# First weights loaded one after another, Q and latent tiles over four PSUM banks, half of the first norm's copies on ScalarE, first key tiles inside the Q tiles

## What was changed

1. The four small loads go out on ScalarE's queue. `wkv` is issued when `wq[0]` has landed, `wq[1]` when `wkv` has. A sixth cast batch goes ahead of attention, and the batches start at other Q tiles.
2. Q and latent tiles share banks 0, 1, 4, 5 in turn, so a tile waits for the fourth tile before it; `q_t` and `q_copy` come two tiles late instead of one.
3. The half of each `ln1T` copy that reads bank 7 goes to ScalarE.
4. Six key tiles instead of four start ahead of attention, at other steps, and from Q tile 57 on two of the four key steps of a tile stand between the halves of its 16 matmuls.
5. The last two Q transposes move into attention steps 0 and 1; the first scores no longer wait for the whole of `qT`.

```diff
-        return -27 + 5 * i          # i < 4: first step of key tile i
+        return (-26, -22, -18, -14, -6, -2)[i]      # i < 6
...
-K_SQ, K_V, K_RED, K_RS, K_NORM, K_TR = 1, 3, 4, 5, 8, 11
+K_SQ, K_V, K_RED, K_RS = 1, 2, 3, 4
+def k_norm(i): return kb_of(i) + (6 if i < 6 else 8)
+def k_tr(i):   return kb_of(i) + (8 if i < 6 else 11)
...
+TILES = []
+for _n in range(64):
+    TILES.append(("q", _n))
+    if _n < 32 and _n % 8 == 3:
+        TILES += [("l", _n // 8 * 4 + _d) for _d in range(4)]
+TPOS = {x: m for m, x in enumerate(TILES)}
+QBANK = [(0, 1, 4, 5)[TPOS["q", n] % 4] for n in range(64)]
+LBANK = [(0, 1, 4, 5)[TPOS["l", i] % 4] for i in range(16)]
... GpSimd
-            load_halves(wkv, wkv_h, d_kv)
             g.wait_ge(d_sm, 64)
             g.memset(qwc[0:32, :], 1.0).then_inc(s_cst, 1)
-            g.wait_ge(s_ln, 1)
+            g.wait_ge(d_wq[0], 32)
+            load_halves(wkv, wkv_h, d_kv)
+            g.wait_ge(d_kv, 32)
             load_halves(wq[1], wq_h[1], d_wq[1])
-            g.wait_ge(s_Q, 12)
+            g.wait_ge(s_Q, 8)
             cast_batch(0)
+            g.wait_ge(s_Q, 14)
+            cast_batch(1)
             g.wait_ge(s_Q, 20)
-            cast_batch(1)
+            cast_batch(2)
... VectorE
             def ln_copy(c):
-                for p in range(2):
-                    v.wait_ge(s_lT, 2 * c + p + 1)
-                    v.tensor_copy(view(ln1T, c * 2048 + p * 1024, [[1, 1024]]), bankh[6 + p]
-                                  ).then_inc(s_lE, 1)
+                v.wait_ge(s_lT, 2 * c + 1)
+                v.tensor_copy(view(ln1T, c * 2048, [[1, 1024]]), bankh[6]).then_inc(s_lE, 1)
...
+                if n >= QKV0:
+                    key_steps(its_of(n)[0:2])
                 q_post(n)
-                if n >= 1:
-                    q_copy(n - 1)
+                if n >= 2:
+                    q_copy(n - 2)
... ScalarE
+            def ln_copy(c):
+                s.wait_ge(s_lT, 2 * c + 2)
+                s.activation(view(ln1T, c * 2048 + 1024, [[1, 1024]]), bankh[7], AF.Copy
+                             ).then_inc(s_lF, 1)
...
+                if n >= QKV0:
+                    key_part(its_of(n)[0])
+                    key_part(its_of(n)[1])
                 s.wait_ge(s_Q, n + 1)
...
+            s.wait_ge(s_qro, 64)
             for it in range(0, 643):
... TensorE
+            def bank_free(m):
+                if m >= 4:
+                    kind, k = TILES[m - 4]
+                    if kind == "q":
+                        t.wait_ge(s_qn, k + 1)
+                    else:
+                        t.wait_ge(s_latE, k + 1)
...
             for n in range(64):
-                q_mm(n)
+                if n < QKV0:
+                    q_mm(n)
+                else:
+                    q_mm(n, range(0, 8))
+                    key_steps(its_of(n)[0:2])
+                    q_mm(n, range(8, 16))
                 if n in LN_TR:
                     ln_t(LN_TR[n])
-                if n >= 1:
-                    q_t(n - 1)
+                if n >= 2:
+                    q_t(n - 2)
...
-            q_t(63)
-            t.wait_ge(s_qE, 64)
             t.wait_ge(s_ones, 2)
...
                 if it <= LAST:
                     score(it)
+                if it < 2:
+                    q_t(62 + it)
```

More of the change, by code:

```diff
@@ L66, in kb_of @@
 def kb_of(i):
-    if i < 4:
-        return -27 + 5 * i
+    if i < 6:
+        return (-26, -22, -18, -14, -6, -2)[i]
     if i < 8:
-        return -5 + 5 * (i - 4)
+        return 4 + 5 * (i - 6)
     if i < 16:
@@ L76, with k_norm, k_tr, its_of @@
 KB = {kb_of(i): i for i in range(64)}
-K_SQ, K_V, K_RED, K_RS, K_NORM, K_TR = 1, 3, 4, 5, 8, 11
+K_SQ, K_V, K_RED, K_RS = 1, 2, 3, 4
+def k_norm(i):
+    return kb_of(i) + (6 if i < 6 else 8)
+def k_tr(i):
+    return kb_of(i) + (8 if i < 6 else 11)
+NORM_AT = {k_norm(i): i for i in range(64)}
 IT0 = -28
 QKV0 = 57
-TSEQ = sorted([(kb_of(i) + K_TR, 0, i) for i in range(64)] +
+def its_of(n):
+    return range(IT0 + 4 * (n - QKV0), IT0 + 4 * (n - QKV0) + 4)
+TSEQ = sorted([(k_tr(i), 0, i) for i in range(64)] +
               [(UNIT_END[u] + 6, 1, u) for u in range(64)])
@@ L189, in build_nc @@
     ktokb = [sb(f"ktokb{i}", [4, 128], BF16, R34 + 49152 + 1024 * i) for i in range(4)]
-    ktok = [ktoka[i % 2] if i < 5 else ktokb[i % 4] for i in range(64)]
-    KFREE = [None if i < 2 or 5 <= i < 9 else i - 2 if i < 5 else i - 4 for i in range(64)]
+    ktok = [ktoka[i % 2] if i < 6 else ktokb[i % 4] for i in range(64)]
+    KFREE = [None if i < 2 or 6 <= i < 10 else i - 2 if i < 6 else i - 4 for i in range(64)]
     ksq = sb("ksq", [4, 128], F32, Z + 9216)
@@ L267, in build_nc @@
         s_lE = sem("s_lE")
+        s_lF = sem("s_lF")
         s_m2 = sem("s_m2")
@@ L315, in sync_prog @@
             sy.dma_start(out=xa[0], in_=x_h[0:128, :]).then_inc(d_xa[0], 16)
[L316 to L321, removed]
             for c in range(1, 16):
@@ L420, in gpsimd_prog @@
             load_halves(wq[1], wq_h[3], d_wq[3])
-            cast_batch(2)
-            g.wait_ge(s_Q, 40)
+            g.wait_ge(s_Q, 34)
             cast_batch(3)
+            g.wait_ge(s_Q, 41)
+            cast_batch(4)
             g.wait_ge(s_Q, QEND[2] + 1)
             load_cast(wv, wv_h, d_wv)
-            cast_batch(4)
+            g.wait_ge(s_Q, 51)
+            cast_batch(5)
             g.wait_ge(s_Q, 57)
@@ L449, in gpsimd_prog @@
                 key_part(it)
-                if it % 48 == 20 and 5 + it // 48 < 16:
-                    cast_batch(5 + it // 48)
+                if it % 46 == 20 and 6 + it // 46 < 16:
+                    cast_batch(6 + it // 46)
                 if it == 518:
@@ L555, in q_post @@
                     v.wait_ge(s_qT, n - 1)
-                v.tensor_tensor(qn[n % 2], view(bank[n % 2], 0, [[128, 4], [1, 128]]),
+                v.tensor_tensor(qn[n % 2], view(bank[QBANK[n]], 0, [[128, 4], [1, 128]]),
                                 view(qr[n % 2], 0, [[1, 4], [0, 128]]), OP.mult).then_inc(s_qn, 1)
@@ L584, in key_part @@
                     v.tensor_reduce(kss[i % 2], ksq, axis=AX, op=OP.add).then_inc(s_kred, 1)
-                if it - K_NORM in KB:
-                    i = KB[it - K_NORM]
+                if it in NORM_AT:
+                    i = NORM_AT[it]
                     v.wait_ge(s_krs, i + 1)
@@ L606, in out_copy, with key_steps @@
                               ).then_inc(s_TE, 1)
+            def key_steps(its):
+                for it in its:
+                    key_part(it)
+                    for kind, i in TAT.get(it, []):
+                        key_copy(i)
             v.wait_ge(s_cst, 2)
@@ L619, in vector_prog @@
                 if n >= QKV0:
[L620 to L624, removed]
+                    key_steps(its_of(n)[2:4])
             def av_out(u):
@@ L630, in av_out @@
                     v.wait_ge(s_T, TIDX[1, u - 2] + 1)
+                else:
+                    v.wait_ge(s_qT, 64)
                 v.wait_ge(s_av, UNIT_END[u] + 1)
@@ L641, in vector_prog @@
             for it in range(0, 644):
+                if it < 2:
+                    q_copy(62 + it)
                 if 1 <= it <= 640 and diag_of(it - 1) >= 0:
@@ L717, in scalar_prog @@
         def scalar_prog(s):
+            s.dma_start(out=qwc, in_=qw_h).then_inc(d_sm, 16)
+            s.dma_start(out=kwc, in_=kw_h).then_inc(d_sm, 16)
+            s.dma_start(out=qwb, in_=bass.AP(qwr_h.tensor, 0, [[0, 128], [1, 128]])
+                        ).then_inc(d_sm, 16)
+            s.dma_start(out=kwb, in_=bass.AP(kwr_h.tensor, 0, [[0, 128], [1, 128]])
+                        ).then_inc(d_sm, 16)
             s.wait_ge(s_ang, 1)
@@ L737, in scalar_prog @@
             s.activation(nb, bnd, AF.Sqrt, scale=128.0).then_inc(s_bsq, 1)
-            for c in range(1, 3):
-                root(c + 1)
-                apply(c)
+            root(2)
+            apply(1)
+            ln_copy(0)
+            root(3)
+            apply(2)
+            ln_copy(1)
             apply(3)
+            ln_copy(2)
+            ln_copy(3)
             def key_part(it):
@@ L759, in scalar_prog @@
                         s.wait_ge(s_lat, i + 1)
-                        s.activation(latT[:, dl, tb * 512:tb * 512 + 512], bank[4 + i % 2], AF.Copy
+                        s.activation(latT[:, dl, tb * 512:tb * 512 + 512], bank[LBANK[i]], AF.Copy
                                      ).then_inc(s_latE, 1)
+                if n >= QKV0:
+                    key_part(its_of(n)[0])
+                    key_part(its_of(n)[1])
                 s.wait_ge(s_Q, n + 1)
@@ L765, in scalar_prog @@
                 for hh in range(4):
-                    a = s.activation(sqj[:, hh, :], bank[n % 2][:, hh * 128:(hh + 1) * 128], AF.Square,
+                    a = s.activation(sqj[:, hh, :], bank[QBANK[n]][:, hh * 128:(hh + 1) * 128], AF.Square,
                                      accum_out=qss[n % 2][:, hh:hh + 1])
```

(40 more changed lines are left out.)

## The program it belongs to

```python
def layer(x):
    h = layernorm(x)
    q = rope(rmsnorm((h @ wq).reshape(b, s, 16, 128)))      # wq 2048 x 2048
    latent = h @ w_kv_down                                  # 2048 x 512
    v = (latent @ wv).reshape(b, s, 16, 128)
    k = concat([rope(latent @ w_k_rope), latent @ w_k_nope])  # 64 + 64 per head
    k = rmsnorm(k)
    a = causal_softmax(q @ k.T / sqrt(128)) @ v
    x = x + a @ wo                                          # 2048 x 2048
    h = layernorm(x) @ W1.T                                 # 2048 x 8192
    a = gelu(clip(round(h / 0.1)) * 0.1)
    return x + a @ W2.T                                     # 8192 x 2048
```

## The kernel as it stood

| | us |
|---|---|
| median of 3 runs (lowest to highest) | 3022.8 (3022.43 to 3437.7) |
| the profiled execution, own time | 3023.18 |
| its span on the slowest core | 3021.6 |
| TensorE matmul busy (15104 instructions) | 2799.5, 93% |
| VectorE busy | 1008.6, 33% |
| ScalarE busy | 747.8, 25% |
| GpSimd busy | 228.2, 8% |

### Its profile

One profiled execution on the slowest core, in us unless ns is written; L12 is line 12 of the kernel. 1 busy time (PEld: TensorE's weight loads), 2 busy tenths in 40 slices (PEclk: granted clock), 3 DMA queues, 4 the chain that ended last, 5 costly groups with the idle time before them and its releaser, 6 DMA issues.

```text
span 3021.6 us, 43570 instructions; the slowest of 8 cores (3013.9 to 3021.6 us)
## 1 busy us (share of the span) xinstructions
PE 2799.5 (93%) x15104; PEld 1359.5 (45%) x15104; DVE 1008.6 (33%) x2486; ACT 747.8 (25%) x1624; POOL 228.2 (8%) x369
## 2 busy tenths in 40 slices
PE   3779976888888999999999999999999999999999
PEld 1334433545555544444444444444444444444444
DVE  4443546676764344433100233100233000333000
ACT  2332324777678411111000111000111000111000
POOL 0000113444341000000000000000000000000000
PEclk9999998999999999999999999999999999999999
DMA  8366983989889643554676544666545666545663
GB/s 197 84 105 86 124 105 43 99 99 112 99 99 153 157 151 140 174 154 154 176 193 184 166 152 152 181 195 181 166 152 164 181 181 181 167 153 167 179 186 103
DMA packets 109841, 445.47 MB, mean 147 GB/s; under 512 B 13632, under 2 KB 13888, under 8 KB 101440
## 3 DMA queue, kind: packets, MB, share of 16 engines
q1 hardware_dynamic: 90432, 335.72, 36.6%
q0 software_dynamic: 9984, 90.19, 24.7%
q10 hardware_dynamic: 9216, 16.78, 2.3%
HBM read 499.25 MB, written 100.66 MB: 199 GB/s over the span
## 4 chain that ended last, share of the span: by engine, by line
PE 78%; DVE 6%; ACT 6%; issue 4%; POOL 2%; DVEq 2%; DMA 1%; ACTq 0%; SPq 0%; POOLq 0%
PE b L1049 29%; PE b L1021 29%; PE b L974 7%; PE b L843 4%; ACT pt L783 3%; PE b L931 2%; ACT sqj L766 1%; PE b L948 1%; PE b L878 1%; PE b L829 1%; DMA xa<-x 1%; PE b L867 1%; DVE bn L495 1%; DVE qn L556 1%; DVE rt L464 1%
## 5 line engine op out<-in xcount | busy, mean ns | idle before, releaser
L1049 PE MATMUL b<-wr,act 128*128 128x512 bf16 x4096 | 884.7, 379 | 0.0
L1021 PE MATMUL b<-qT,wr 128*128 128x512 bf16 x4032 | 870.9, 379 | 0.0
L1049 PEld LDWEIGHTS b<-wr,act 128*128 128x128 bf16 x4096 | 400.8, 98 | 483.3
L1021 PEld LDWEIGHTS b<-qT,wr 128*128 128x128 bf16 x4032 | 394.5, 98 | 475.5
L800 ACT ACTIVATE act<-t 128x512 bf16<-128x512 f32 x256 | 161.2, 630 | 1382.8 <-DVE t L695 1382.8
L783 ACT ACTIVATE pt<-b,nb 128x512 bf16<-128x512 f32 (+3 forms) x640 | 372.0, 621 | 109.5 <-PE b L931 101.7
L690 DVE TENSOR_SCALAR t<-b 128x512 f32<-128x512 f32 x256 | 177.0, 691 | 555.0 <-PE b L1021 555.0
L712 DVE TENSOR_TENSOR xr<-b,xr 128x512 f32<-128x512 f32 x64 | 44.3, 691 | 838.1 <-PE b L1049 838.1
L931 PE MATMUL b<-qT,kT 128*128 128x512 bf16 (+3 forms) x640 | 223.3, 351 | 41.0 <-ACT pt L783 30.3
L843 PE MATMUL b<-wq,ln1T 128*128 128x512 bf16 x1024 | 244.3, 394 | 0.0
L948 PE MATMUL b<-v,pt 128*128 128x129 bf16 x2176 | 228.6, 222 | 2.2 <-DVE pt L646 1.4
(11 more groups left out here) (119 smaller groups left out, 1475.1 us busy)
## 6 DMA issues: line engine op xcount, KB each, us to landing
wr<-w2b SPq DMA_DIRECT2D x256, 512.0 KB, 4.1
wr<-w1b SPq DMA_DIRECT2D x252, 512.0 KB, 3.9
w1b<-w1p POOLq DMA_DIRECT2D x64, 512.0 KB, 29.8
w2b<-w2p POOLq DMA_DIRECT2D x64, 512.0 KB, 26.1
xa<-x SPq DMA_DIRECT2D x16, 1024.0 KB, 9.6
xd<-x SPq DMA_DIRECT2D x16, 1024.0 KB, 5.5
x2s<-xd SPq DMA_DIRECT2D x16, 1024.0 KB, 4.2
xr<-x2s SPq DMA_DIRECT2D x64, 256.0 KB, 6.5
```

The source lines that it names most:

```text
L1021: mm = t.matmul(bank[4 * (tb % 2) + fc % 4], wt[:, dc * 128:(dc + 1) * 128], qT[:, dc, tb * 512:(tb + 1) * 512], start=(dc == 0), stop=(dc ...
L1049: return t.matmul(bank[b0 + tcl], act[:, col, tcl * 128:(tcl + 1) * 128], wt[:, fs * 512:(fs + 1) * 512], start=(fc == 0), stop=(fc == 63))
```

## Forecast, written ahead of the run

TensorE is full from 1100 us on, so all gain must come from the first 475 us, where it waits. Terms 10 + 38 + 6 + 22 + 6 = 82 us off 3022.8 give 2941, with DMA queueing 2945 us, range 2918 to 2982.

## On the chip

The kernel now needs 1.6% less time.

The changed kernel takes 2970.2 us in its profiled execution and 2978.79 us in another undisturbed one; the ratio to the kernel before is 0.9839, with a 95% interval of 0.9805 to 0.9874. That is 1.6% faster, and the whole interval lies within 2% of the kernel before. (In two further executions one die was granted a lower clock, as also happens with the kernel before; the ratio leaves those out.) The forecast was 2945 us, so the gain is 44 and 53 us in the two executions where 78 were expected.

A forecast was written before the change was run, and what follows sets the result against it.

The forecast's parts named there:

- held back for DMA queueing: Whole kernel: a small allowance on the summed gain, raising the forecast from 2941 to 2945 us.
- The terms of the forecast ahead of the first score: Before attention: start 10 us, norm, Q and latent tiles 38, later Q tiles 6, key tiles 22.
- the norm stretch was sized at 38 us: Norm, Q and latent tiles: four banks and transposes two tiles late remove most TensorE waits and some clock loss, 38 us.
- Key tiles, forecast 22 us: First K matmul to first score: halves of Q tiles between and six key tiles cut 63 us to about 41.
- The side named as the strongest against: Early casts fill GpSimd's queue, x, wq[2] and wv land late: about 2985 us; within 2% had 0.24.
- Start, forecast 10 us: Kernel start: with wkv held back, x and wq[0] share DMA with less; first Q tile about 10 us earlier.
- Q tiles and attention, forecast 6 and 6: Q tiles after the norm lose short waits, 6 us; attention has two key tiles fewer and no Q-transpose wait, 6 us.

## Review

### Why the prediction was right in direction and too large

The change was forecast to take 82 us off, 78 with 4 held back for DMA queueing. By the mean of the cores it took 56: the start to the first Q tile went from 54.1 to 46.9 us, the norm stretch (first Q tile to last latent tile) from 233.8 to 217.6, the Q tiles behind it from 119.9 to 110.6, the key tiles from 64.3 to 50.9, and attention from 535.8 to 525.8. The slowest core gained less, 3022.8 us to 2970.2 and 2978.79. That the gain lies ahead of the projection and that the projection and the MLP stay was right. Of the three classes the likelier one, faster by over 2% (0.74), did not come; the ratio of 0.9839 is within 2% (0.24).

**Main cause.** The change removed waits that did cost time, and the cast batches set earlier took part of that gain back. In the norm stretch the gain came from the four banks: with two banks put back alone it took 237.2 us, because each of three groups of four latent tiles again stood 6.1 to 8.4 us in its middle for a copy by ScalarE (once 17.5 us, beside a late chunk of x). In the key tiles TensorE's waits for v fell from 19.9 us to 2.6. With no cast batch ahead of attention the norm stretch took 207.0 us, the key tiles 39.5, and the first attention score came at 404.1 us instead of 425.9. The terms of the forecast ahead of the first score add up to 76 us, and 46 came (472.1 to 425.9 us): 22 of the missing 30 are these casts.

**The steps that failed.** Two terms were mis-sized. The sum held back 4 us for DMA queueing, and the early casts cost 22 us ahead of the first score. And the norm stretch was sized at 38 us by reading TensorE's 36 us of waits for qn, the scaled Q tile, as "two-bank and one-tile-late waits, on the path". These waits did go (36.4 us to 1.7), but the stretch lost 16.2 us, and 26.8 with the early casts out. Between the groups of latent tiles it was never TensorE's: there one chunk of x is normalized for every two Q tiles, and the time from one such chunk to the next was 14.7 to 15.0 us before and 14.4 to 14.9 after. ScalarE and VectorE pace it by taking turns: each Q tile is squared by one and scaled by the other, and VectorE finished the factors by which ScalarE normalizes the chunk only behind a Q tile's scaling. With the factors moved ahead of the scaling, and the early casts out, the same time fell to 11.3 us and the stretch to 189.8 us, 44.0 below before. The waits for qn that lay there were slack; only the turns that hold a group of latent tiles gained by the banks, 18.7 us with four and 27.5 with two. The view of TensorE's waits names who came last, and here that engine was itself waiting.

**Key tiles, forecast 22 us, measured 13.4.** The forecast was that they wait for the single bank's turn of K, copy, V, copy, and gain by standing between halves of Q tiles. The size was right but for the casts: with no early casts they took 39.5 us, 24.8 off. The 11 us between are one load, for which TensorE waited 10.9 us. `wv` was issued while a cast batch issued 25.8 us earlier was still on its way (that batch landed 35.8 us later), and took 49.6 us to land. It took 19.4 us with the casts moved, where the batch ahead of it had just landed, and 16.5 with no early casts.

**The side named as the strongest against.** That the earlier casts make x, wq[2] and `wv` late was named and forecast to leave 2985 us. It came true in part, for x and `wv` (TensorE shows no wait for wq[2]), and costs the 22 us ahead of the first score. One case is plain in ScalarE's timeline after the change (start us, length us; in brackets the idle time before and what ended it):

```profile
219.42 0.29 ACT L765 ACTIVATE sd<-mv,eps 128x1 f32<-128x1 f32 x1 [14.19 <-DVE mv L525]
219.63 2.04 ACT L811 ACTIVATE latT<-b 128x512 bf16<-128x512 f32 x4
```

The root of the last chunk waits for statistics of an x chunk that took 42.8 us to land; the latent copies behind it in the program need no x, and wait with it, and TensorE waits 11.2 us for them. The Trainium skill, page "PSUM — Partial Sum Buffer", section "Engine vs sequencer instructions", says that ScalarE's queue is strictly first in, first out. The trace agrees: the four tiles were made by 209.2 us, and their copies start at 219.6, 0.2 us after the root does. Taking the batches out is no cure by itself: with 16 of them in attention the kernel took 3082.4 us, and with two of the six moved into attention and the others later, the 23 us gained ahead of attention came back as 27 us in the projection, where `wo` is queued behind them. So the kernel with the casts moved took 2974.83 and 2977.71 us, no better than the change.

**Start, forecast 10 us, measured 7.2.** The first chunk's transposes came some 10 us earlier (at 22.1 us instead of 32.6), the second chunk's did not (40.4 and 40.2). The chain of waits after the change shows why (start us, length us, what):

```profile
2.47 28.48 DMA kwb<-kwr
...
34.86 0.69 DVE bn L523
...
38.02 2.10 ACT lna L771
```

VectorE needs the last of the four small loads before it takes the third chunk's statistics and finishes the second chunk. Moved to ScalarE's queue, that load took 28.5 us where it had taken 17.8, and VectorE stood 10.7 us for it. No run put it back. The Trainium skill, "DMA: Bandwidth & Descriptors", section "Issuing engines are not separate DMA queues", says that transfers started by ScalarE, SyncE or GpSimd run on the same 16 engines and interleave; the trace agrees as far as it goes: another issuer did not get the load in sooner.

**Q tiles and attention, forecast 6 and 6, measured 9.3 and 10.0.** In these Q tiles TensorE waited 6.0 us for qn before, and after the change it is busy for the whole stretch (110.1 us on the slowest core). With two banks put back the stretch kept its 110.6 us, so this is not the banks' doing. In attention its waits for key transposes fell from 28.0 us (17.4 and 10.6) to 6.6 (2.1 and 4.5); the key chain's earlier steps fit that, but no run took them alone, and the cause stays open.

### What to carry to other kernels

When the busiest engine waits for many short results of another, follow the producer back one more step: if two helper engines wait for each other in turn, more buffers do not shorten that turn, and the start-to-start time of one repeated operation on a helper shows it in three lines. Background transfers have to be placed by the loads that are due next, on their own queue (`wv`, `wo`) or on another (x): the load that they are moved in front of pays. A gain ahead of a stage counts only when the next load that this stage needs comes forward too.

### What was not expected of the hardware

A chunk of x (1 MB) landed in 14.6 us by the median after the change and in 7.9 us with the casts moved; with VectorE's factors moved ahead and the casts left early, one took 66.8 us. How late it is differs by core, so that in this last run, one program on equal work, the eight cores ended between 2954.1 and 2985.0 us. And a wait can cost more than itself: with the casts moved, projection groups of 16 matmuls took 5.2 and 6.4 us after waits of 7.8 and 12.8 us for `wo`, where such a group takes 3.6. The granted clock was 0.69 and 0.55 in these two groups, and 1.00 in the group ahead of the waits; so both ran in part at the lower of the clock's two levels.
